# Longer warm-up, an earlier key rounding, a converting load for w1's first chunk, and first sums tile by tile

**Profiler page.** One profiled execution on the slowest core, in us unless ns is written; L12 is line 12 of the kernel. 1 busy time (PEld: TensorE's weight loads), 2 busy tenths in 40 slices (PEclk: granted clock), 3 DMA queues, 4 the chain that ended last, 5 costly groups with the idle time before them and its releaser, 6 DMA issues.

```text
span 191.5 us, 3862 instructions; the slowest of 8 cores (189.1 to 191.5 us)
## 1 busy us (share of the span) xinstructions
PE 170.1 (89%) x1386; PEld 139.3 (73%) x1386; DVE 142.0 (74%) x242; ACT 116.7 (61%) x233; POOL 112.1 (59%) x181
## 2 busy tenths in 40 slices
PE   7698969799779969399999698999999999999784
PEld 6377958589669948298878476778887878777463
DVE  0888869789999998962325988789789886753263
ACT  4146991456890556126333979988879887788210
POOL 3151398599999999990435878666585810012030
PEclk9979999999999999858999999999999999999999
DMA  3999600993543302300061200000000000000002
GB/s 91 344 282 348 214 3 0 276 375 65 193 192 94 127 0 65 157 0 0 0 217 38 77 1 1 5 4 1 6 3 3 5 4 1 1 5 5 0 15 94
DMA packets 4210, 15.85 MB, mean 83 GB/s; under 512 B 480, under 2 KB 1248, under 8 KB 2784
## 3 DMA queue, kind: packets, MB, share of 16 engines
q1 hardware_dynamic: 4192, 15.62, 24.3%
HBM read 15.02 MB, written 0.52 MB: 81 GB/s over the span
## 4 chain that ended last, share of the span: by engine, by line
PE 49%; POOL 23%; DVE 11%; ACT 9%; DMA 3%; issue 2%; SPq 1%; ACTq 0%; POOLq 0%; DVEq 0%
PE banks L382 17%; PE banks L581 9%; PE banks L614 8%; PE banks L603 8%; POOL kstg L1109 6%; POOL rbuf L1091 5%; POOL kr L1099 3%; DMA ct<-in_ctx 3%; POOL kstg L1107 2%; POOL kr L1096 2%; POOL kstg L1106 2%; DVE ang L852 2%; DVE w1l L916 2%; POOL x L1174 1%; PE banks L496 1%
## 5 line engine op out<-in xcount | busy, mean ns | idle before, releaser
L1006 DVE TENSOR_REDUCE nmx<-banks 128x1 f32<-128x512 f32 x64 | 42.2, 686 | 9.5 <-PE banks L581 8.3
L801 ACT ACTIVATE wt<-banks 128x512 f32<-128x512 f32 x64 | 35.7, 588 | 3.9 <-PE banks L603 2.4
L581 PE MATMUL banks<-kst,qst 128*128 128x512 f32 x64 | 28.1, 450 | 0.3 <-DVE nmx L1006 0.2
L603 PE MATMUL banks<-qst,kst 128*128 128x256 f32 x128 | 27.9, 306 | 0.5 <-ACT wt L801 0.5
L603 PEld LDWEIGHTS banks<-qst,kst 128*128 128x128 f32 x128 | 20.3, 189 | 5.4 <-ACT wt L801 2.8
L382 PE MATMUL banks<-x2h,w1h 128*128 128x256 f32 x64 | 19.4, 304 | 0.1
L382 PE MATMUL banks<-x2l,w1h 128*128 128x256 f32 x64 | 19.2, 300 | 0.0
L382 PE MATMUL banks<-x2h,w1l 128*128 128x256 f32 x64 | 19.1, 298 | 0.0
L614 PE MATMUL banks<-wt,va 128*17 128x128 f32 x512 | 17.1, 274 | 0.4 <-ACT wt L801 0.4
L1063 POOL TENSOR_TENSOR rstd<-veps,small_sb 128x1 f32<-128x1 f32 x8 | 4.4, 553 | 22.0 <-DVE veps L867 22.0
L730 ACT ACTIVATE g<-banks,small_sb 128x256 f32<-128x256 f32 x16 | 6.7, 470 | 16.1 <-PE banks L382 16.1
(11 more groups left out here) (179 smaller groups left out, 450.4 us busy)
## 6 DMA issues: line engine op xcount, KB each, us to landing
w1r<-in_w SPq DMA_DIRECT2D x4, 1024.0 KB, 13.1
w2r<-in_w SPq DMA_DIRECT2D x4, 1024.0 KB, 8.6
wkv<-in_wkv SPq DMA_DIRECT2D x2, 512.0 KB, 7.3
w1r<-in_l_wq SPq DMA_DIRECT2D x1, 1024.0 KB, 4.8
w2r<-in_l_wout SPq DMA_DIRECT2D x1, 1024.0 KB, 5.2
w2r<-in_l_wt SPq DMA_DIRECT2D x1, 1024.0 KB, 4.8
ct<-in_ctx SPq DMA_DIRECT2D x2, 256.0 KB, 4.5
x<-in_x SPq DMA_DIRECT2D x1, 512.0 KB, 6.8
```

The source lines that it names most:

```text
L581: pe.matmul(wait_bank(pe, "M", (u, n)), qst[:, u % RING, n // 2, n % 2, :], kst[:, 2 * q + n // 2, :], start=True, stop=True).then_inc(fil ...
L603: mm = pe.matmul(bank[number % SCORE_BANKS][:, pr * 2 * P:(pr + 1) * 2 * P], kst[:, 2 * q + pr, cols(n)], qst[:, u % RING, pr].rearrange(" ...
L801: act.activation(wt[:, number % WT_RING, :], bank[number % SCORE_BANKS], ACT.Exp, scale=float(HD) ** -0.5).then_inc(exp_done, 1)
L1006: dve.tensor_reduce(nmx[:, u, n:n + 1], group(dve, "M", (u, n)), AX.X, ALU.max, negate=True).then_inc(emptied("M", (u, n)), 1)
```

**Old kernel.**

| | before |
|---|---|
| time, median of 3 runs | 192.99 us (192.68 to 193.49) |
| the profiled execution's own time | 193.33 us |
| its span, slowest core (all cores) | 191.5 us (189.1 to 191.5) |
| TensorE busy | 170.1 us (89%) |
| VectorE busy | 142.0 us (74%) |
| ScalarE busy | 116.7 us (61%) |
| GpSimd busy | 112.1 us (59%) |
| granted clock at 8 to 9, 9 to 12, 12 to 13 us | 0.87, 0.50, 0.93 |
| loads at 5 to 6, 6 to 7, 7 to 8 us | 389, 360, 334 GB/s |
| GpSimd rounds and subtracts for the values' weights | from 22.63 us, 1.06 us; from 23.78 us, 2.36 us |

**Computes.**

```python
x = x + xattn0(layernorm(x), ctx)      # q = ctx Wq + bq, k = ctx Wk + bk, softmax(q k^T) over 512; x_m = logits @ attention^T
x = x + ffn(layernorm(x))              # router weight * (gelu(x w1 + b1) w2 + b2), 512 of 512 tokens taken; w1 is 512 x 2048
x = x + xattn1(layernorm(x), ctx, pos) # 32 heads of 16, rotary embedding of queries and keys, Wkv of 256 x 1024, Wout
x = x + layernorm(x) @ ternary(W).T + bias
```

**Patch.** WARM_UP goes from 10 to 18. kh is rounded before the sines and cosines. A DMA on GpSimd's queue loads w1's first chunk a second time, from float32 in memory to fp32r in `w1h[0]`, in place of ScalarE's rounding. VectorE's subtraction `w1_rest(0)` moves ahead of the rests of XT and AT. TensorE finishes the XM sum of the first tile before it begins the second, and VectorE does the sum, the moments and the normalisation of a tile before those of the next.

```diff
--- before.py
+++ after.py
@@ -50,7 +50,7 @@
 STAGE_RING = 4
 SCORE_BANKS = 2
 LEAD = 3
-WARM_UP = 10
+WARM_UP = 18
 KEEP_UP = 6
 
 
@@ -260,6 +260,7 @@
 
 
         ld = {n: sem("ld_" + n) for n in ("small", "wqk", "ct0", "ct1", "x", "wk", "wv", "rw", "b2", "bout", "bias")}
+        ld_w1_hi = sem("ld_w1_hi")
         ld_w1 = [sem("ld_w1_%d" % c) for c in range(CHUNKS + 1)]
         ld_w2 = [sem("ld_w2_%d" % c) for c in range(CHUNKS + 2)]
 
@@ -441,17 +442,16 @@
                     tr = pe.transpose(dst[:, cols(i)], att[:, i, cols(k)], ident)
                 tr.then_inc(filled("AT", k), 1)
 
-            for k in range(CT):
-                pe.wait_ge(at_hi, k + 1)
-                for i in range(T):
-                    if k == 0:
-                        wait_read(pe, "XT", i)
-                        wait_bank(pe, "XM", i)
-                    product(bank[PLAN["XM", i][0]], [(a_[:, k, cols(i)], atth[:, k, :]) for a_ in (xth, xtl)], k == 0, False)
             for i in range(T):
-                for k in range(CT):
-                    wait_read(pe, "AT", k)
-                    mm = product(bank[PLAN["XM", i][0]], [(xth[:, k, cols(i)], attl[:, k, :])], False, k == CT - 1)
+                wait_read(pe, "XT", i)
+                dst = wait_bank(pe, "XM", i)
+                for n, (x_, a_) in enumerate(((xth, atth), (xtl, atth), (xth, attl))):
+                    for k in range(CT):
+                        if n == 0:
+                            pe.wait_ge(at_hi, k + 1)
+                        elif n == 2:
+                            wait_read(pe, "AT", k)
+                        mm = product(dst, [(x_[:, k, cols(i)], a_[:, k, :])], n == 0 and k == 0, n == 2 and k == CT - 1)
                 mm.then_inc(filled("XM", i), 1)
 
             pe.wait_ge(wkv_hi, 2)
@@ -466,7 +466,8 @@
             def hidden(p):
 
                 c = p // 2
-                pe.wait_ge(w1_his, c + 1)
+                if c:
+                    pe.wait_ge(w1_his, c)
                 pe.wait_ge(w1_los, c + 1)
                 s = c % SLOTS
                 dst = wait_bank(pe, "F1", p)
@@ -642,7 +643,7 @@
                     ternary(i, k)
 
             second(3, 1, (0,))
-            pe.wait_ge(w1_his, CHUNK_Q + 1)
+            pe.wait_ge(w1_his, CHUNK_Q)
             pe.wait_ge(w1_los, CHUNK_Q + 1)
             for part in range(3):
                 queries(0, part)
@@ -669,14 +670,14 @@
             act.wait_ge(ld["small"], 16)
             act.activation(qh[:], group(act, "QKP", 0), ACT.Identity, bias=bqk[:, 0:1]).then_inc(qk_hi, 1)
 
+            act.activation(kh[:], group(act, "QKP", 1), ACT.Identity, bias=bqk[:, 1:2]).then_inc(qk_hi, 1)
+
             act.wait_ge(angles, 9)
             for n, dst in ((0, cosd), (1, sind)):
                 a_ = ang[:, n].rearrange("p t a f -> p t (a f)")
                 act.activation(dst[:, :, :, 0], a_, ACT.Sin, scale=1.0 if n == 0 else -1.0)
                 last = act.activation(dst[:, :, :, 1], a_, ACT.Sin)
                 last.then_inc(tables, 1)
-            act.activation(kh[:], group(act, "QKP", 1), ACT.Identity, bias=bqk[:, 1:2]).then_inc(qk_hi, 1)
-
             act.activation(warm[:, 2:3], minus_half, ACT.Exp)
             for i in range(CT):
                 act.wait_ge(e_max, i + 1)
@@ -706,7 +707,6 @@
                 key_copy(i)
             for i in range(T):
                 round_tokens("XT", i, xth, xt_hi)
-            w1_round(0)
             for k in range(CT):
                 act.activation(atth[:, k, :], group(act, "AT", k), ACT.Copy).then_inc(at_hi, 1)
             w1_round(1)
@@ -905,16 +905,21 @@
             for i in range(CT):
                 dve.wait_ge(e_rec, i + 1)
                 dve.tensor_scalar(att[:, i, :], att[:, i, :], rrec[:, i:i + 1], None, ALU.mult).then_inc(att_done, 1)
+            def w1_rest(c):
+                if c == 0:
+                    dve.wait_ge(ld_w1[0], 16)
+                    dve.wait_ge(ld_w1_hi, 16)
+                else:
+                    dve.wait_ge(w1_his, c)
+                dve.tensor_tensor(w1l[c % SLOTS][:], w1r[c % SLOTS][:], f32(w1h[c % SLOTS][:]), ALU.subtract).then_inc(w1_los, 1)
+
+            w1_rest(0)
             for i in range(T):
                 rest_tokens("XT", i, xtl, xth, xt_hi)
             for k in range(CT):
                 dve.wait_ge(at_hi, k + 1)
                 dve.tensor_tensor(attl[:, k, :], bank[PLAN["AT", k][0]], f32(atth[:, k, :]), ALU.subtract).then_inc(emptied("AT", k), 1)
 
-            def w1_rest(c):
-                dve.wait_ge(w1_his, c + 1)
-                dve.tensor_tensor(w1l[c % SLOTS][:], w1r[c % SLOTS][:], f32(w1h[c % SLOTS][:]), ALU.subtract).then_inc(w1_los, 1)
-
             def w2_rest(c):
                 dve.wait_ge(w2_his, c + 1)
                 dve.tensor_tensor(w2l[c % SLOTS][:], w2r[c % SLOTS][:], f32(w2h[c % SLOTS][:]), ALU.subtract).then_inc(w2_los, 1)
@@ -922,15 +927,11 @@
             def xm_add(i):
                 dve.tensor_tensor(x[:, i, :], group(dve, "XM", i), x[:, i, :], ALU.add).then_inc(emptied("XM", i), 1)
 
-            w1_rest(0)
-            xm_add(0)
-            wait_read(dve, "XM", 0)
-            ln_moments(1, 0)
-            xm_add(1)
-            ln_apply(1, 0)
-            wait_read(dve, "XM", 1)
-            ln_moments(1, 1)
-            ln_apply(1, 1)
+            for i in range(T):
+                xm_add(i)
+                wait_read(dve, "XM", i)
+                ln_moments(1, i)
+                ln_apply(1, i)
             for i in range(T):
                 rest_tokens("X2T", i, x2l, x2h, x2_hi)
 
@@ -1069,6 +1070,7 @@
             pool.memset(ones[:], 1.0)
             pool.memset(scl[:], 0.0)
             pool.memset(va[:, :, :, HD:HD + 1], 1.0).then_inc(const_set, 1)
+            pool.dma_start(w1h[0][:], t["w1"][0]).then_inc(ld_w1_hi, 16)
             for half, name in enumerate(("wk", "wv")):
                 pool.wait_ge(ld[name], 16)
                 if half == 1:
```

**Effect.** New time over old: 1.0222, so slower.

| | before | after |
|---|---|---|
| time, median | 193.19 us (192.68 to 193.49, 4 runs) | 197.59 us (197.28 to 198.45, 4 runs) |
| span of the profiled execution, slowest core | 191.5 us | 195.4 us |
| first maximum of the scores (`nmax`), mean of the cores, latest | 15.78, 16.68 us | 18.26, 20.17 us |
| GpSimd starts on the key weights, mean, latest | 10.04, 11.34 us | 12.99, 14.66 us |

The ratio is 1.0222, with an interval of 1.018 to 1.0264: the change makes the kernel 2.2% slower. The last two lines are read from the timelines of all eight cores of each profiled execution. In the experiments some executions ran with two or more cores at a granted clock near 0.84 and took 200 to 206 us; comparisons of times leave them out, and the run with the scores ahead of the key products has no others.

A forecast was written before the change was run, and what follows sets the result against it. After 35 us GpSimd's chain of key rotations and stages was taken to bound the kernel. Gains of 0.2 us from the start and likeliest 0.5 from the middle, 0.7 of 193.0, gave 192.3 us, range 190.4 to 194.6.

The forecast's parts named there:

- the other side: Strongest slower case: the extra megabyte delays ctx over 2 us, the clock falls in the gap, scores start 1.2 us late: 194.4 us.
- The failed step: Start: key weights and ctx's second half 1 to 3 us later, scores 0.2 us earlier in all (0.6 earlier to 1 later).
- The second term: Start: with 18 warm-up products the twelve first products could run at full clock; granted clock was 0.50 at 9 to 12 us.
- kl came earlier than forecast: Start: kh no longer behind four sines, so kl starts some 0.5 us earlier, bounded by VectorE's angles, which end at 12.98.
- The middle: GpSimd held about 2 us at the value-weight split; first rstd from 33.12 to near 32.8, second gains about nothing.
- its likeliest gain of 0.5 us: Middle: 0 to 1.4 us gained, likeliest 0.5; up to 1.4 if GpSimd isn't held.
- The carry to the end: After 35 us: what moves GpSimd's chain of key rotations and stages moves the end about one for one.
- 1.5 us either way: Next 50 us after the middle: how GpSimd and VectorE fall against each other can add or take 1.5 us.

**Why the prediction was wrong.**

The forecast was 192.3 us, a small gain; measured were 197.6, beyond the range (190.4 to 194.6) and beyond the 194.4 us given for the other side.

**The main cause is one megabyte of load at the wrong moment.** The change loads w1's first chunk a second time, from GpSimd's queue at 2.3 us, beside everything that the first products wait for. The kernel before with this load alone took 197.5 us, and with the same load without conversion 197.3 us, against 194.1 for the kernel before beside them (medians). Without the load, but with the longer warm-up, the early kh and the new order of the sums, it took 194.7. In the changed kernel the key weights came 2.95 us later on average (12.99 for 10.04 us). TensorE has eight products with these weights in front of the attention scores. With those behind the scores, and the load as it was, the first maximum of the scores came at 15.4 us on average instead of 18.3.

**The failed step: what the late weights cost.** The prediction had the size of the delay ("1 to 3 us later", measured 2.95) but then let the scores start 0.2 us earlier in all, and at worst 1 us later. It took kl, the rest of the rounded keys kh, as their bound, and didn't add up the weights' own path: landing, 1.05 us of rounding on GpSimd, eight products, the first three of the scores. At full clock this path takes 3.93 us from the rounding's start to the first maximum (11.67 to 15.60 us, core 7 after); core 1 of the trace before already showed it, 3.96 us (9.73 to 13.69). The prediction also read the weights' landing from one core, at 9.02 us, while they came up to 11.34 us on the others. On that one core a delay of 3 us gives 9.02 + 3 + 3.93 = 15.95 us, still ahead of its first maximum at 16.10, so there the weights alone would have cost nothing. On the core where they came last it gives 11.34 + 3 + 3.93 = 18.3 us, against a latest maximum of 16.7. That sum could have been made beforehand.

**The second term, which was left out: the clock after the gap.** The prediction counted on full clock from a longer warm-up. It came: at 8 to 12 us, while the twelve first products ran, the granted clock was 1.00, and those without a wait started 0.23 us apart; before, most of them started 0.43 apart on seven of the eight cores. But TensorE then idled on every core until the weights came, 1.25 us on core 7 and 1.84 to 4.04 us on the others, and on those seven the granted clock fell to 0.50, which is 1.2 GHz, during the key products. Two cores show the price. Core 7 had its weights at 11.67 us, core 0 at 11.87. TensorE on core 7 was granted 1.00 throughout and the first maximum came at 15.60; on core 0 the clock was 0.50 at 14 to 17 us and the maximum came at 17.40. That is 1.8 us later for 0.2 us of weights, so 1.6 us of clock. The other cores agree: from the rounding's start to the first maximum they took 5.2 to 5.5 us, and core 7 3.93. For the latest core the loss of 3.5 us (20.17 for 16.68) is then some 1.9 us of weights and 1.6 of clock. On core 0, the one that the prediction had read, the 1.3 us lost (17.40 for 16.10) are clock alone. The Trainium skill, in "TensorE: Matmul & The Clock Gate" under "HAM oscillation — how this bites in real kernels", describes this for a matmul that waits for each next load: the wait throttles the engine again, and the work behind it starts at the low clock. The trace agrees on the slowest core, where the key products start 0.46 and 0.43 us apart from the first on; on core 0 the first four still came 0.23 to 0.34 us apart, and the low clock shows from the fourth on.

**kl came earlier than forecast, and it didn't help.** The prediction had it 0.5 us earlier, held by the angles on VectorE. It came 1.74 us earlier on average. With the warm-up and the early kh alone, and the weights on time, it was 1.0 us (12.71 for 13.70). The late weights added to it: before, on three cores, the angles took some 3.9 us beside GpSimd's split of the key weights, and 0.84 us on all cores after, where the split came later.

**The strongest way to the other side was named for the wrong load.** It had ctx over 2 us late. ctx was not late: the rounding of its second half started at 7.50 us on average for 7.57 before. It stood ahead of the key weights and x in its queue, and these paid. (The 194.4 us given there is also 0.2 us more than its own terms, 193.0 and 1.2.) The Trainium skill, in "DMA: Bandwidth & Descriptors" under "Issuing engines are not separate DMA queues", says that loads started by different engines run on the same 16 DMA engines and interleave. The trace agrees: on the slowest core the load issued at 2.30 us from GpSimd took 11.1 us, and the key and value weights, half a megabyte each, took 12.7 us to land (median of the two), where they had taken 9.3 on the same core before.

**The middle was right in its mechanism, and its likeliest gain of 0.5 us was 0.** The prediction said that GpSimd would be held about 2 us at its split of the value weights (measured 1.9: 2.95 for 1.05), that the first inverse root would gain 0.3 us (measured 0.73, counted from the softmax's scaling) and the second nothing (measured 0.00). The new order of the sums alone costs 0.7 us, measured without the load, and moving w1's rounding off ScalarE and its subtraction forward gives as much back. The Trainium skill, in "SBUF — State Buffer" under "Terms", describes the pair of ports that VectorE and GpSimd share as exclusive and held for a whole instruction. The trace agrees: GpSimd's 2.95 us rounding, 1.05 us when alone, ran beside a 2.29 us subtraction of VectorE and ended 0.9 us behind it.

**The carry to the end was right.** What the scores lost at 16 to 20 us arrived whole: from the second x of GpSimd to the end it is 153.9 us after and 154.0 before, on the slowest cores, and over the eight cores the first maximum moved by 2.5 us on average and the span by 2.4. The prediction allowed 1.5 us either way for how VectorE and GpSimd fall against each other. This did not show on the slowest cores here; in the kernel with the new order of sums and without the load this last part ran from 149.4 to 155.3 us over the cores, so it can differ by more than the prediction allowed, and the cause of that stays open.

**What the start can bring without the load:** with the longer warm-up and the early kh alone the first maximum came 0.95 us earlier on average. As a time this was not resolved (ratio 0.998, 0.991 to 1.005).

**What to carry to other kernels.**

Before adding a load at the start, list for every load already queued what waits for it and with how much slack, and run each one's path to the first common product again with the delay in it; a weight that arrives long before its bound can become the bound. Do this for the core where each load lands last, and not only for the core with the longest span. Taking a rounding off a compute engine by loading the operand twice is paid in bytes; with the queues near full neither place tried here (2.3 and 13.8 us) was free. An engine that runs its program in order should have the work whose operands come last behind the work whose operands are there: with the scores first, their first maximum came 2.9 us earlier on average.

**What was not expected of the hardware.**

- A load that converts float32 to fp32r cost what a plain one costs: 10.8 and 10.7 us to landing for the same megabyte on the slowest cores (9.3 and 9.2 on the average of eight), key weights at 13.00 and 13.09 us on average.
- The same megabyte issued near 13.8 us, behind the first loads, still took 12.35 us, while the 16 DMA engines were busy nearly throughout. At the two places tried, the place decided which work waited, and changed the load's own time little.
- The same load lands at different times on the cores of one chip, and not always last on the same core: in one execution of the changed kernel the key weights reached GpSimd between 11.67 and 14.66 us, before between 8.84 and 11.34. On core 7 they came first in both, and last (15.02 us) with the scores first. The time is that of the slowest core, so a mean landing says too little.
- Three small VectorE operations on the angles took 3.88 us beside GpSimd's split of the key weights, and 0.84 us ahead of it.
